# Splitting the layer-norm statistics over two slots and issuing the load of x first

## What was changed

Three things move, and the arithmetic stays. `statistics` is cut in two: the two `bn_stats` stay in slot 5, and the aggregation with the first guess of 1/std goes to slot 7. Newton's iteration on GpSimd goes from slot 7 to slot 8. The load of x goes from slot 1, behind x1's store and one transpose, to slot 0 ahead of that store. In the first iteration (`i = -1`) both halves of the statistics stay in one slot.

```diff
-    X_LOAD, RES_LOAD, C_LOAD, GATE_LOAD, ROWS_LOAD = 1, 2, 9, 12, 13
-    LN_SLOT, NEWTON_SLOT, XN_SLOT = 5, 7, 13
+    X_LOAD, RES_LOAD, C_LOAD, GATE_LOAD, ROWS_LOAD = 0, 2, 9, 12, 13
+    LN_SLOT, GUESS_SLOT, NEWTON_SLOT, XN_SLOT = 5, 7, 8, 13
...
                     if (bh := lagging(i, s, TURN_LAG)):
                         turn(head(*bh))
+                    if s == X_LOAD and has(i, 2):
+                        wait(sp, xt_done, ln.times(T, -T))
+                        sp.dma_start(x_of(ln)[:], row(x_v, ln)).then_inc(x_loaded[ln.k % 2], DMA)
                     if s == (2 if is_end(i) else 0) and has(i, -2):
                         sp.wait_ge(x1_made, (i + -2).times(T, T))
                         sp.dma_start(row(x1_v, i + -2), x_res[:]).then_inc(x1_stored, DMA)
...
-                    if s == X_LOAD and has(i, 2):
-                        wait(sp, xt_done, ln.times(T, -T))
-                        sp.dma_start(x_of(ln)[:], row(x_v, ln)).then_inc(x_loaded[ln.k % 2], DMA)
...
-            def statistics(ln):
+            def row_statistics(ln):
 
                 dve.wait_ge(x_loaded[ln.k % 2], DMA * (ln.k // 2 + 1))
                 for t in range(T):
                     dve.bn_stats(stats[:, t, :], x_of(ln)[:, t, :]).then_inc(norm_chain, 1)
+
+            def statistics(ln):
+
                 dve.wait_ge(norm_chain, ln.times(NORM_STEPS, T))
                 wait(dve, xn_made, ln.times(T))
...
+            row_statistics(At(0, 2, 0))
             statistics(At(0, 2, 0))
...
                     if s == places(i).moments and has(i, 2):
+                        row_statistics(ln)
+                    if s == (GUESS_SLOT if i.k >= 0 else places(i).moments) and has(i, 2):
                         statistics(ln)
```

## What the kernel has to compute

```python
def _layernorm(x, axis=-1, eps=1e-05):
    m = jnp.mean(x, axis=axis, keepdims=True)
    v = jnp.var(x, axis=axis, keepdims=True)
    return (x - m) / jnp.sqrt(v + eps)

# x: (16, 256, 512) float32, 16 heads of 32
x = x + tanh(g_xattn[0]) * xattn(_layernorm(x), ctx_1024, Wq, Wk, Wv, Wo, bo)   # causal softmax attention
x = x + tanh(g_ffn[0]) * ffn(_layernorm(x), router_w, w_gate, w_up, w_down, ...)  # top 6 of 8 experts + a shared one
```

## Where the time went without the edit

| | |
|---|---|
| median of 3 runs (lowest, highest) | 1853.76 us (1851.68, 1855.23) |
| the profiled execution, its span | 1855.56 us, 1852.9 us |
| mean granted clock of TensorE | 0.988 |
| busy: TensorE, VectorE, ScalarE, GpSimd | 96%, 75%, 52%, 49% |
| load of x_in to landing, min / median / max, 160 to 520 us | 4.2 / 4.4 / 5.7 us |
| bn_stats of a 128x512 tile of x, median | 0.68 us |
| bn_aggr of a tile, median | 0.166 us |

### One profiled run, no edit

The page is one execution under the profiler, slowest core; times in us unless marked ns, Lnnn a source line. Parts: engine busy times, 40 slices in busy tenths (PEclk is TensorE's granted clock), DMA queues, the critical chain, the costliest instruction groups (busy, mean ns, idle before and its releaser), DMA issues.

```text
span 1852.9 us, 33849 instructions
## 1 busy us (share of the span) xinstructions
PE 1784.4 (96%) x11904; PEld 1492.8 (81%) x11904; DVE 1392.1 (75%) x3117; ACT 961.8 (52%) x2260; POOL 912.9 (49%) x1185
## 2 busy tenths in 40 slices
PE   6899999999996999999999999999999999999999
PEld 5888888888885788888778878878888887888887
DVE  5677777777777877777977777788777778777776
ACT  4888788888887433433433333444333444333431
POOL 3677777777767443444533434543343462333330
PEclk8999999999997999999999999999999999999999
DMA  4778778987897312211142121123212113211111
GB/s 153 130 151 165 151 163 166 183 165 165 165 188 150 125 56 80 69 57 46 46 136 81 45 80 46 58 68 114 80 52 74 46 57 117 77 46 57 46 47 46
DMA packets 301000, 182.84 MB, mean 99 GB/s; under 512 B 210080, under 2 KB 265376, under 8 KB 300832
## 3 DMA queue, kind: packets, MB, share of 16 engines
q1 hardware_dynamic: 300832, 180.69, 40.0%
HBM read 111.43 MB, written 18.87 MB: 70 GB/s over the span
## 4 chain that ended last, share of the span: by engine, by line
PE 66%; DVE 13%; POOL 7%; issue 6%; DMA 4%; ACT 3%; SPq 1%; POOLq 0%; DVEq 0%; ACTq 0%
PE gate_up L1308 31%; PE down L1825 18%; PE bank L802 10%; PE scores L911 2%; DVE ops_lo L1165 2%; DVE acc L1676 2%; POOL halves L495 2%; POOL hidden L1524 1%; DMA c_in<-in_ctx_t 1%; PE rows_t L792 1%; DVE probs L732 1%; ACT probs L605 1%; DMA x_res<-in_x 1%; PE y_values L933 1%; DVE xo_lo L1110 1%
## 5 line engine op out<-in xcount | busy, mean ns | idle before, releaser
L1308 PE MATMUL gate_up<-xo_hi,ops_hi 128*128 128x512 f32 x1120 | 440.0, 393 | 14.1 <-DVE gated L1284 5.2
L1308 PE MATMUL gate_up<-xo_lo,ops_hi 128*128 128x512 f32 x1120 | 436.1, 389 | 0.0
L1308 PE MATMUL gate_up<-xo_hi,ops_lo 128*128 128x512 f32 x1120 | 436.0, 389 | 0.0
L495 POOL TENSOR_TENSOR halves<-probs,halves 128x384 f16<-128x384 f32 x244 | 223.1, 928 | 84.8 <-ACT halves L599 84.0
L1308 PEld LDWEIGHTS gate_up<-xo_hi,ops_hi 128*128 128x128 f32 x1120 | 210.2, 188 | 67.6 <-DVE gated L1284 10.5
L1676 DVE SCALAR_TENSOR_TENSOR acc<-down,scale,acc 128x512 f32<-128x512 f32 x320 | 238.1, 745 | 34.8 <-PE down L1825 34.3
L1524 POOL TENSOR_TENSOR hidden<-hidden,gated 128x512 f32<-128x512 f32 x120 | 157.2, 1317 | 190.1 <-DVE hidden L1289 170.5
L1825 PE MATMUL down<-d_hi,h_hi 128*128 128x512 f32 x640 | 249.1, 389 | 0.0
L1825 PE MATMUL down<-d_lo,h_hi 128*128 128x512 f32 x640 | 249.0, 389 | 0.0
L1825 PE MATMUL down<-d_hi,h_lo 128*128 128x512 f32 x640 | 249.0, 389 | 0.0
L1308 PEld LDWEIGHTS gate_up<-xo_lo,ops_hi 128*128 128x128 f32 x1120 | 210.2, 188 | 43.9
(11 more groups left out here) (189 smaller groups left out, 4213.2 us busy)
## 6 DMA issues: line engine op xcount, KB each, us to landing
g_raw<-in_w_gate SPq DMA_DIRECT2D x40, 512.0 KB, 3.6
u_raw<-in_w_up SPq DMA_DIRECT2D x40, 512.0 KB, 3.6
d_raw<-in_w_down SPq DMA_DIRECT2D x40, 512.0 KB, 3.4
c_in<-in_ctx_t SPq DMA_DIRECT2D x16, 512.0 KB, 4.4
x_res<-in_x SPq DMA_DIRECT2D x16, 512.0 KB, 5.8
x_between<-x_res SPq DMA_DIRECT2D x16, 512.0 KB, 3.4
acc<-x_between SPq DMA_DIRECT2D x32, 256.0 KB, 4.7
out<-acc SPq DMA_DIRECT2D x32, 256.0 KB, 3.3
```

The lines of the kernel that those rows point to most:

```text
L495: pool.tensor_tensor(halves[k % HALVES][:, 1, :], probs[k % RING][:], halves[k % HALVES][:, 0, :], ALU.subtract).then_inc(p_lo_made, 1)
L1308: ins = pe.matmul(gu_ps[bank][:], ops[x][:, which, a, c, :], xo[y][:, b, c, :], start=(begins and c == 0 and i == 0), stop=(c == CH - 1 an ...
```

## Measured

Change in run time: -0.46%.

| | before | after |
|---|---|---|
| median of 11 runs (lowest, highest) | 1854.79 us (1851.17, 1861.98) | 1846.80 us (1844.35, 1850.15) |
| ratio after / before, 95% interval | | 0.9954 [0.9942, 0.9966] |
| the profiled execution, its span | 1855.56 us, 1852.9 us | 1847.29 us, 1845.4 us |
| mean granted clock of TensorE | 0.988 | 0.989 |
| start of the last score group | 577.39 us | 569.62 us |

The kernel is 0.46% faster: 8.0 us between the two medians, 8.5 us by the ratio. The profiles agree: the last group of scores starts 7.77 us earlier, and the expert part after it takes the same time. So the whole gain arises before the expert part: 1.7 us of it ahead of the first scores, and 6.1 us in the attention part.

The account below looks back on a forecast made before the run. The prediction took TensorE to set the attention part's pace, holding at each third score group for VectorE's last y of the batch before. Sum: 1853.8 - 2 - 3.5 + 1 = 1849.3 us, range 1840 to 1857.

Parts of the forecast that it names:

- a term that was counted as nothing: On GpSimd, Newton one slot later lets one more half through first and may send the next context load earlier; nothing counted.
- The late iterations: In the attention part's late iterations, stalls behind a late x shrink with its earlier load and the moved aggregation: 3 to 4 us.
- About 1 us: x1's store goes out 0.57 us later, shares DMA engines with the load, and the residual's reload waits: about 1 us loss.
- about 2 us: Taking the aggregation out of slot 5 gains about 2 us over nine steady iterations and the four before them.
- The 0.2 us for a steady iteration: TensorE waits only 0.2 us for y in a steady iteration, so each gives back 0.2 us and no more.
- the claim that the aggregation in slot 7 delays no maxima: On VectorE in slot 7, the aggregation runs while TensorE makes the scores, so it should delay no maxima; no loss counted.

## Review

### Why the number was right and the reasons were not

The forecast was 1849.3 us, 4.5 us faster, and the kernel took 1846.8 us, 8.0 us faster than the median before. The direction and the range held. The terms of the sum did not.

**The main cause was a term that was counted as nothing.** The prediction named the effect, that Newton one slot later might send the next context load earlier, and gave it no time. Newton's iteration on GpSimd moved alone, from slot 7 to slot 8, took the kernel to 1843.2 us (ratio 0.9931), and the context load moved alone, from slot 9 to slot 8 with Newton left in its slot, to 1841.6 us (0.9928). With the rest of the change kept and the context load put back late it took 1876.1 us. So the gain is the earlier context load, which went out 25.0 to 27.1 us after the first scores of an iteration before and 21.9 to 23.9 us after them in the kernel after. In the kernel before, ScalarE waited for the context twelve times from 100 to 520 us, 17.5 us in total, with GpSimd behind it. Both take their work in order, so the exponentials, halves, transposes, and with them the load of x, came late. In three entries this reached TensorE as stalls that ended in a wait for y of 1.25 to 3.52 us. With Newton's slot alone these three entries are 5.90, 1.97 and 1.08 us shorter, which is 8.95 of the 9.8 us gained between the first scores and the last. The prediction had looked only at what TensorE waited for directly, and at the last link of it.

**The late iterations were seen, and their cure was given to the wrong part.** The 3 to 4 us from stalls behind a late x were credited to the earlier load of x. Those stalls were worth more: the groups of slots 8 and 12 of entry 4 came 3.61 + 2.24 = 5.85 us sooner after the change, as TensorE no longer stood idle for 3.52 us and its granted clock no longer fell from 1.00 to 0.50. But they shrink or vanish with Newton's slot moved alone too: one wait for y of 1.05 us is left. The longest stall was partly chance. Its load of x went out no later than others, took 6.00 us to land, and was followed by small VectorE operations that took 3.2 us in place of 0.7 us. It landed 13.6 us after the first scores; a load that landed at 12.8 us in another entry led to a wait of 0.25 us. With Newton's slot alone the load goes out 1.2 us sooner, so with the same 6.00 us it would have landed at 12.4 us. It took 4.4 us there, and whether the shorter landing too is the earlier context's doing, no run shows. The load of x first, moved alone, removed the 3.52 us stall and still made the kernel slower, 1864.5 us (1.0048).

**The price of the early load was looked for in the wrong place.** About 1 us was set aside for x1's store and the reload of the residual. What the early load did, moved alone, was put the last transpose of an entry behind 1 MB of load and store: that transpose landed after 6.6 us in the median, where it takes 3.6 us behind the store alone, and TensorE waited for transposes 16.0 us in 11 waits. In the full change three such waits are left, 2.7 us, and none with Newton in slot 8 and the early load but no split. The Trainium skill, in DMA: Bandwidth & Descriptors, Queues, rings and completion order, says that a DMA engine consumes the descriptors of one queue in ring order; the later landing behind two transfers, 6.6 us against 3.6 us behind one, agrees.

**The split, taking the aggregation of the statistics off the path to y, was credited with about 2 us and gave nothing back.** The 0.2 us for a steady iteration was read rightly: the group of slot 8 starts 0.27 us earlier. But the claim that the aggregation in slot 7 delays no maxima failed. There it meets GpSimd's adds of the bias to x_res in nearly every entry, and operations of 0.17 us took up to 1.26 us. The following group comes 0.34 us later in an ordinary entry and 1.2 us later in some, so the net is a small loss. In entry 6, where the adds came later, the operations took 0.17 us and the following group was not delayed. The prediction had seen 1.22 us for one such operation in the kernel before, behind the late load, and did not ask what GpSimd did at that time: it was adding the bias. The Trainium skill, in SBUF — State Buffer, Who interferes with whom, says that a VectorE instruction in a two-port mode, which `tensor_scalar` can enter, and a GpSimd instruction exclude each other for a whole instruction. The traces agree: the slow operations are at most about as long as one GpSimd add of 1.28 us, and from 100 to 520 us, in all eight kernels, no such operation took over 0.172 us without a GpSimd instruction beside it. Which mode they ran in no trace shows.

**What adds up by luck.** By the ratios, Newton's slot alone is worth 12.8 us (0.0069 of 1855.2 us) and the whole change 8.5 us. The split and the early load together thus give back about 4 us. The forecast credited 5.5 us to two parts that earned nothing and took off 1 us; the chip gave 12.8 us for a part that was counted as nothing and took off about 4 us. That 4.5 us and 8.5 us lie on the same side is luck. How the two share the 4 us is open by time, since the kernels without one of them took 1844.2 us each with overlapping intervals; in one profiled execution of each, the split costs 2.1 us alone, and 4.0 us beside the early load, which costs nothing without it. Also open is 1.7 us at the start: the first scores come at 39.3 us before and 37.6 us after, with a granted clock from 24 to 28 us of 0.57 and 1.00. The kernel before with only the context load moved starts them at 37.6 us as well, with a clock of 1.00, though it does the same as the kernel before up to there. So the parts that were moved are not needed for it; its cause, and whether it comes in every execution, is not shown.

### What to carry to other kernels

Where one queue issues everything in order, ask of each load which transpose or store it stands behind, and what that one waits for; moving 3.6 us of GpSimd work by one slot, or one load by one slot in the queue, made this kernel 0.7% faster. Look also at the waits of engines that are not the bottleneck when they recur in every iteration: they show how little margin is left before a disturbance reaches the one that is. A large load issued "as early as possible" can be too early if a small transfer that the bottleneck needs stands behind it.

### What the runs showed of the hardware

Small VectorE operations of 128x2 take 0.17 us, and mostly 0.6 to 1.26 us while GpSimd runs adds of 1.28 us or makes halves (0.92 us) beside them. A transpose issued behind a load and a store of 512 KB each landed after 6.6 us in the median (4.8 to 7.03 us), and after 3.6 us behind the store alone. In a stall of TensorE of 3.52 us the granted clock fell to 0.50 and stayed there in each microsecond from 192 to 198 us, 5 us beyond the stall's end, while TensorE worked again; the entry with that stall took 39.6 us, and 33.7 us in the kernels with an earlier context load and the statistics whole.
